# Two attention stages with results stored whole to DRAM and loaded as full rows, an interleaved job order, a wide first router, and a reordered capacity router

## The diff under test

Both attentions store all 128 rows of a group's result to DRAM instead of the four rows of sums, load the sums from there, and load the head rows from there into an array without gaps; the inverse sums come back by one transfer for a group instead of four. The head attention's output product takes one array of 128 full rows for a batch where it took four arrays with gaps, and its normalisation runs once per batch; its result buffers fall from 7 to 4. Maxima pairs are taken from one running list: an extra one before each projection or output, and one left out at a later step. The first router's weights are loaded in the normalisation before it, its logits are made with the experts as output rows (four batches at partitions 0, 32, 64 and 96) and transposed. The capacity layer makes all logits first, turns the rows between the limits, does most of the fallback products after the limits, and has GpSimd make three of the five weighted tables.

```diff
# both attentions (head attention shown)
-    sums1 = nc.dram_tensor("sums1", [NGR, HG, T], F32).ap()
+    sums1 = nc.dram_tensor("sums1", [NGR, 128, T], F32).ap()
-                sp.dma_start(sums1[n], o[n % NOB][8:128:32, :]).then_inc(sums_stored, 16)
+                sp.dma_start(sums1[n], o[n % NOB][:, :]).then_inc(sums_stored, 16)
                 sp.wait_ge(sums_stored, 16 * (n + 1))
...
-                sp.dma_start(flat[n % 2][:, :], sums1[n].rearrange("j (x t) -> (j x) t", x=32)).then_inc(flat_loaded, 16)
+                sp.dma_start(flat[n % 2][:, :], sums1[n, 8:128:32].rearrange("j (x t) -> j x t", x=32)).then_inc(flat_loaded, 16)
...
-                for j in range(HG):
-                    sp.dma_start(inv[n % 2][32 * j:32 * j + 32, :], inv1[n, j].partition_broadcast(32)).then_inc(inv_loaded, 16)
+                if n:
+                    sp.wait_ge(o_packed, 16 * n)
+                at = 32 * (n % NG)
+                sp.dma_start(inv[n // NG % 2][at:at + 32, :], inv1[n].unsqueeze(1).broadcast_to([HG, 8, T])).then_inc(inv_loaded, 16)
+                sp.dma_start(packed[n // NG % 2][at:at + 32, :], sums1[n].rearrange("(j r) t -> j r t", r=32)[:, 0:8, :]).then_inc(o_packed, 16)
# head attention: output and order
-    NB, PR, NBUF, NOB, NLOAD, MIX = 3, 4, 4, 7, 12, 16
+    NB, PR, NBUF, NOB, NLOAD, MIX = 3, 4, 4, 4, 12, 16
+            SKIP.add(((b - 1) * NG + k // 4, (5, 7, 13, 15)[k % 4]))
+        SKIP |= {((b + 1) * NG + g, i) for g in (2, 3) for i in (5,)}
-                for g in range(g0, g1):
-                    last = pe.matmul(ps_st[item[key] % 2][:, 0, :], Wo[:, g, :], o[(b * NG + g) % NOB][:, c * CH:(c + 1) * CH],
-                                     start=(g == 0), stop=(g == NG - 1))
+                pe.matmul(to[:, 0, :], Wo[:, 0, :], packed[b % 2][:, c * CH:(c + 1) * CH], start=True, stop=True).then_inc(st_ready, 1)
...
                     scores(n, i, 1)
-                    if not follows:
-                        maxima(n + s // NPAIR, s % NPAIR)
+                    if not follows and (n, i) not in SKIP:
+                        next_maxima()
                     if n + i:
                         values(n if i else n - 1, (i - 1) % NI)
+                    next_maxima()
                     if key and key[0] == "out":
-                        output(key, 0, NG // 2)
+                        output(key)
+                        next_maxima()
                     elif key:
                         product(key)
-                    maxima(n + (s + 1) // NPAIR, (s + 1) % NPAIR)
-                    if key and key[0] == "out":
-                        output(key, NG // 2, NG)
+                        next_maxima()
# first router
-            pe.wait_ge(loaded, 16 * NLOAD)
-            for t in range(NT):
-                last = pe.matmul(ps[:, t, :], src[:, t * 128:(t + 1) * 128], Wg[:, :], start=True, stop=True)
+            pe.wait_ge(loaded, 16 * W.count)
+            for c in range(2):
+                for b in range(B):
+                    last = pe.matmul(ps_x[32 * b:32 * b + 32, c, :], Wg[:, :], src[:, batch(b, c)], start=True, stop=True)
+                last.then_inc(made_across, 1)
+            for k in range(NT // B):
+                if k % 4 == 0:
+                    pe.wait_ge(kept_across, k // 4 + 1)
+                last = pe.transpose(ps[:, k, :], across[:, k * 128:(k + 1) * 128], S.ident[:, :])
...
-                    rmsnorm(nc, S, S.hT, xn, "ln2", "rms2")
+                    rmsnorm(nc, S, S.hT, xn, "ln2", "rms2", lambda sp: load_route_weights(sp, S, A))
# capacity layer, TensorE
-            for q in range(NT // 4):
-                last = row_group(q)
+            for i in range(NT):
+                last = pe.matmul(ps_y[0][:, i * X:(i + 1) * X], S.hT[:, i:N:NT], Wr[:, :], start=True, stop=True)
             last.then_inc(routed, 1)
             pe.wait_ge(fb_loaded, 32)
             up(0, 0)
             up(0, 1)
-            pe.wait_ge(rows_kept, NT // 4)
+            row_group(0)
+            row_group(1)
+            for e in range(X):
+                limit_of(e)
+                if e + 2 < NT // 4:
+                    row_group(e + 2)
             up(1, 0)
             up(1, 1)
             pe.wait_ge(chain, 1)
             fb_down(0, 0)
-            limit_of(0)
             fb_down(0, 1)
...
+            pe.wait_ge(based, 1)
+            for k in range(1, 4):
+                up(k + 1, 0)
+                up(k + 1, 1)
+                fb_down(k, 0)
+                fb_down(k, 1)
             for q in range(NBLK):
                 invert(q)
# capacity layer, GpSimd
+            pool.wait_ge(matched, 1)
+            for v in range(2, NV):
+                pool.tensor_tensor(J[:, :, v, :], hot_j[:, :, :], V[:, v, :].unsqueeze(2).broadcast_to([128, KN, ST]), ALU.mult).then_inc(weighted, 1)
```

More of the change, by code:

```diff
@@ L271, in rmsnorm, with _ @@
         block = ctx.enter_context(nc.Block())
+        if issue:
+            @block.sync
+            def _(sp):
+                issue(sp)
         @block.scalar
@@ L737, in spread_sums @@
                 if n:
-                    sp.wait_ge(o_packed, 16 * HG * n)
-                for j in range(HG):
[L740 to L744, removed]
+                    sp.wait_ge(o_packed, 16 * n)
+                    sp.wait_ge(inv_loaded, 16 * n)
+                at = 64 * (n % 2)
+                sp.dma_start(inv[n // 2 % 2][at:at + 64, :], inv0[n].unsqueeze(1).broadcast_to([HG, R, T])).then_inc(inv_loaded, 16)
+                sp.dma_start(packed[n // 2 % 3][at:at + 64, :], sums0[n].rearrange("(j r) t -> j r t", r=32)[:, 1:1 + R, :]).then_inc(o_packed, 16)
             place_maxima(0)
@@ L976, in norm @@
                 groups = 2 * w + hi // 64
-                pool.wait_ge(inv_loaded, 16 * HG * groups)
-                pool.wait_ge(o_packed, 16 * HG * groups)
+                pool.wait_ge(inv_loaded, 16 * groups)
+                pool.wait_ge(o_packed, 16 * groups)
                 pool.tensor_tensor(packed[w % 3][0:hi, cols], packed[w % 3][0:hi, cols], inv[w % 2][0:hi, cols], ALU.mult).then_inc(normed, 1)
@@ L1121, in head_attention @@
     LEAD, TURNS, INVERT_AT = 8, (6, 14), 8
-    NB, PR, NBUF, NOB, NLOAD, MIX = 3, 4, 4, 7, 12, 16
+    NB, PR, NBUF, NOB, NLOAD, MIX = 3, 4, 4, 4, 12, 16
     PROJECT = [(x, c) for x in ("ka", "ct", "x", "y") for c in range(2)]
-    AT = {}
+    AT, SKIP = {}, set()
     for b in range(1, B):
@@ L1160, in head_attention @@
         o = [sb(f"o{i}", [128, T]) for i in range(NOB)]
+        packed = [sb(f"packed{i}", [128, T]) for i in range(2)]
         inv = [sb(f"inv{i}", [128, T]) for i in range(2)]
@@ L1182, in head_attention @@
         inv_stored, inv_loaded, normed, joined = sem("inv_stored"), sem("inv_loaded"), sem("normed"), sem("joined")
+        o_packed = sem("o_packed")
         block = ctx.enter_context(nc.Block())
@@ L1211, in spread_sums @@
                 sp.wait_ge(inv_stored, 16 * (n + 1))
-                if n >= 2:
-                    sp.wait_ge(normed, 2 * (n - 1))
-                for j in range(HG):
-                    sp.dma_start(inv[n % 2][32 * j:32 * j + 32, :], inv1[n, j].partition_broadcast(32)).then_inc(inv_loaded, 16)
+                if n >= 2 * NG:
+                    sp.wait_ge(normed, 2 * (n // NG - 1))
+                    sp.wait_ge(consumed, item["out", n // NG - 2, 1] + 1)
+                if n:
+                    sp.wait_ge(o_packed, 16 * n)
+                at = 32 * (n % NG)
+                sp.dma_start(inv[n // NG % 2][at:at + 32, :], inv1[n].unsqueeze(1).broadcast_to([HG, 8, T])).then_inc(inv_loaded, 16)
+                sp.dma_start(packed[n // NG % 2][at:at + 32, :], sums1[n].rearrange("(j r) t -> j r t", r=32)[:, 0:8, :]).then_inc(o_packed, 16)
             place_maxima(0, 0)
@@ L1257, in product, with output @@
                 last.then_inc(st_ready, 1)
-            def output(key, g0, g1):
+            def output(key):
                 _, b, c = key
-                if g0 == 0:
-                    free_slot(item[key])
-                    pe.wait_ge(normed, 2 * NG * (b + 1))
-                for g in range(g0, g1):
-                    last = pe.matmul(ps_st[item[key] % 2][:, 0, :], Wo[:, g, :], o[(b * NG + g) % NOB][:, c * CH:(c + 1) * CH],
-                                     start=(g == 0), stop=(g == NG - 1))
-                if g1 == NG:
-                    last.then_inc(st_ready, 1)
+                to = free_slot(item[key])
+                pe.wait_ge(normed, 2 * (b + 1))
+                pe.matmul(to[:, 0, :], Wo[:, 0, :], packed[b % 2][:, c * CH:(c + 1) * CH], start=True, stop=True).then_inc(st_ready, 1)
             def maxima(n, u):
-                if n >= NGR:
-                    return
                 if u == 0:
@@ L1331, in spread_last_sums, with out_last @@
                   .then_inc(spread_last, 1)
[L1333 to L1342, removed]
+            def out_last(c, last):
+                cols = slice(c * CH, (c + 1) * CH)
```

(103 more changed lines are left out.)

48 lines of the change are left out of this document (14 added, 34 removed).

## What the kernel has to compute

```python
# layer 0: causal attention, 16 heads, values of width 32
att = softmax(where(mask, q @ k.T / sqrt(64), -inf));  y = att @ v;  x = x + y @ Wo
# layer 0: router of the gated experts
logits = rmsnorm(x) @ Wgate + expert_bias              # 8 experts
topk_p, topk_i = top_k(softmax(logits), 2);  topk_p = topk_p / sum(topk_p)
# layer 1: attention over all keys, 16 heads of width 8
attn = softmax(query @ key.T / 12);  out = (attn @ value) @ Wo_w + Wo_b
# layer 1: experts with capacity 320
logits = xf @ Wr;  scores, experts = top_k(softmax(logits), 2)
for e in range(8):
    eligible = (experts == e).any(-1) & ~fb_mask;  rank = cumsum(eligible) - 1
    keep = eligible & (rank < CAP);  fb_mask |= eligible & ~keep     # these take the fallback y_fb
    y[idx(keep)] += w_e * (gelu(xf[idx] @ W1[e] + b1[e]) @ W2[e] + b2[e])
```

## The kernel as it stood

| what | value |
|---|---|
| time, median of 3 | 2147.85 us (2146.82 to 2149.98) |
| profiled execution, its own time | 2157.23 us |
| its span in the trace | 2155.4 us |
| busy: PE, DVE, ACT, POOL | 86%, 68%, 52%, 30% |
| DMA share of 16 engines, hardware queue | 10.8% |
| 512 KB from zeroed memory to rows, issue to landing | 4.9 us |
| 128 KB of inverse sums, issue to landing | 2.7 us |

### Its profile

How to read it: one execution, slowest core, us unless ns; L and a number is a source line. 1 busy time by engine, 2 the same in 40 slices (tenths; PEclk the granted TensorE clock), 3 DMA queues, 4 the chain that set the end, 5 groups by cost and what they waited for, 6 DMA issues and landing times. The chain is left out here.

```text
span 2155.4 us, 33041 instructions
## 1 busy us (share of the span) xinstructions
PE 1844.5 (86%) x12115; PEld 675.2 (31%) x12115; DVE 1467.7 (68%) x3100; ACT 1111.0 (52%) x1383; POOL 651.5 (30%) x790
## 2 busy tenths in 40 slices
PE   7455899999999999998599868888888888887888
PEld 3123333333333333332433312112211211113556
DVE  5864666667666666763244588998998899973533
ACT  4302245444445444444224258878777778774422
POOL 0032454634544455412115012303412511010052
PEclk9776699999999999999599879999999999998889
DMA  4000001000000001000121001102101111003114
GB/s 126 0 1 1 1 2 22 12 12 12 12 12 13 12 12 22 12 12 12 23 104 65 15 21 55 43 32 68 52 29 37 51 57 36 27 22 110 52 33 134
DMA packets 59333, 74.14 MB, mean 34 GB/s; under 512 B 24468, under 2 KB 40980, under 8 KB 59044
## 3 DMA queue, kind: packets, MB, share of 16 engines
q1 hardware_dynamic: 57604, 68.35, 10.8%
q0 software_dynamic: 1280, 2.62, 0.4%
q10 hardware_dynamic: 288, 1.05, 0.1%
HBM read 46.22 MB, written 16.98 MB: 29 GB/s over the span
## 5 line engine op out<-in xcount | busy, mean ns | idle before, releaser
L1568 DVE TENSOR_REDUCE h_m_half<-h_ps_max 128x1 f32<-128x512 f32 x1024 | 635.4, 682 | 62.5 <-PE h_ps_max L1282 60.0
L1454 ACT ACTIVATE h_P<-h_ps_st 128x1024 f32<-128x1024 f32 x512 | 496.9, 1022 | 89.9 <-PE h_ps_st L1298 87.0
L940 ACT ACTIVATE l_P<-l_ps_st 128x1024 f32<-128x1024 f32 (+3 forms) x384 | 306.9, 809 | 291.6 <-PE l_ps_st L819 290.6
L819 PE MATMUL l_ps_st<-l_Q,l_K 64*128 64x512 f32 (+3 forms) x1536 | 330.5, 510 | 0.1
L1018 DVE CUSTOM_DVE_ANT_0 l_masked<-l_ps_t,l_mask 128x384 bf16<-128x384 f32 (+3 forms) x512 | 230.3, 487 | 79.5 <-PE l_ps_t L777 77.9
L1282 PE MATMUL h_ps_max<-h_K,h_Q 48*128 48x512 bf16 x1024 | 204.1, 394 | 91.9 <-DVE h_m_half L1568 90.2
L1308 PE MATMUL h_ps_o<-h_P,h_V 128*9 128x512 f32 x2048 | 268.4, 596 | 0.7 <-ACT h_P L1454 0.5
L1021 DVE TENSOR_REDUCE l_m_half<-l_ps_t 128x1 f32<-128x512 f32 x256 | 164.7, 685 | 97.0 <-PE l_ps_t L777 96.9
L989 POOL TENSOR_SCALAR_AFFINE_SELECT l_P<-l_P 128x256 f32<-128x256 f32 x256 | 103.4, 409 | 384.4 <-ACT l_P L940 383.9
L1298 PE MATMUL h_ps_st<-h_Q,h_K 51*128 51x512 bf16 x1024 | 169.0, 381 | 10.2 <-ACT h_P L1454 3.5
L1282 PEld LDWEIGHTS h_ps_max<-h_K,h_Q 48*128 48x128 bf16 x1024 | 50.3, 93 | 397.3 <-DVE h_m_half L1568 374.9
(11 more groups left out here) (381 smaller groups left out, 2300.1 us busy)
## 6 DMA issues: line engine op xcount, KB each, us to landing
h_inv<-inverse_sums SPq DMA_DIRECT2D x60, 128.0 KB, 2.7
y_rows<-zero SPq DMA_DIRECT2D x8, 512.0 KB, 4.9
h_b<-h_a SPq DMA_DIRECT2D x32, 128.0 KB, 2.0
c_W<-in_W SPq DMA_DIRECT2D x16, 256.0 KB, 6.0
c_back<-y_rows SPq DMA_DIRECT2D x16, 256.0 KB, 5.3
l_packed<-l_o SPq DMA_DIRECT2D x60, 64.0 KB
l_inv<-inverse_sums SPq DMA_DIRECT2D x60, 64.0 KB
k_parts<-h_parts SPq DMA_DIRECT2D x4, 768.0 KB, 4.4
```

The source lines that it names most:

```text
L819: last = pe.matmul(ps_st[x % 2][:, a, 0:w], K[n // NG % 2][rows, kt * 128:(kt + 1) * 128], Q[n % NQ][rows, c, p, q0 - c * CH:q0 - c * CH + ...
L940: act.activation(P[e % PR][:, :, 0:w], ps_st[slot["s", n, i, p] % 2][:, :, 0:w], ACT.Exp, scale=0.125).then_inc(consumed, 1)
L1454: act.activation(P[e % PR][:, :, :], ps_st[x % 2][:, :, :], ACT.Exp, scale=1.0 / 12.0).then_inc(consumed, 1)
L1568: dve.tensor_reduce(m_half[:, half, 2 * p + a, qt:qt + 1], ps_max[:, t % NB, :], AX.X, ALU.max, negate=True)\
```

## Expected

The prediction took VectorE's maxima reductions to set the head attention's pace. From 2148 us it took 30 (head attention), 14 (first router) and 2 (capacity layer), giving 2102 us, range 2080 to 2126.

## Measured

New time over old: 0.9879, so faster.

The changed kernel takes 2123.87 us (median; 2119.85 to 2125.53), 0.9879 of the time before (95% interval 0.9867 to 0.9891): 24 us less.

A forecast was written before the change was run, and what follows sets the result against it.

The forecast's parts named there:

- Head attention, 30 us expected: Head attention: shorter output product and reordered maxima pairs cut VectorE's 60.0 us of waiting for maxima matmuls by 30 us.
- the stores and packed loads ride on the DMA queues: Head attention: whole stores to DRAM, 512 KB instead of 16, and packed loads have most of about 40 us to land.
- half of the 60 us: Head attention: only 30 us of VectorE's 60.0 us wait counted, as TensorE is itself busy 38.4 to 38.8 of 44 us.
- The way to the other side: Head attention queue: waiting 4.9 us per whole store delays maxima rows, 3 us in each of 30 groups; about 2190 us; slower 0.06.
- The first router, 14 us expected: First router: 8.1 us load wait goes, and 13.9 us of passes become about 8; 14 us counted.
- The capacity layer, 2 us expected: Capacity layer: 9.9 us wait for VectorE's table goes, but fallback products delay the inversion and TensorE idles at limits; 2 us.

## Looking back

### Why the prediction was right in direction and nearly twice too large

**The main cause of the outcome.** Of the 24 us, the first router gave 12.9 (with it put back alone the kernel took 2136.78 us instead of 2123.87) and the capacity layer about 4 (put back alone: 2127.80; in the traces it takes 155.1 us instead of 159.6). The head attention gave about 6, though about 29 us of idle time went. The rest was given back to a new wait: TensorE stood 18.4 us for the maxima rows, because two loads of a new form, the inverse sums and the packed result rows, slowed the transfers queued behind them. With the two loads moved behind the maxima rows the kernel took 2104.24 us and that wait fell to 1.4 us; with their outermost dimension changed from 4 to 8, at the same place, it took 2106.46 us and the wait was 7.7. So these two loads, in that form and at that place, cost 17 to 20 us. That the time still fell inside the range, by 2 us, was little more than luck: no term of the sum stood for this loss.

**Head attention, 30 us expected, 6.4 measured.** The step that failed was the sentence that the stores and packed loads ride on the DMA queues with most of a group of 40 us to land. They had that time: the only wait for them, 10.1 us of GpSimd behind the last group, stood at 7.7 us before, for the inverse sums. But what lay behind them in the queue had not: the 768 KB store of query parts landed in 7.1 us instead of 4.1, the loads that need it waited, and the maxima rows behind those came up to 4 us late. The gross gain was sized well: with the two loads moved, the stretch of the reductions took 681.4 us, 25.4 less than before, and VectorE waited 31.4 us for maxima instead of 60.0. Counting half of the 60 us was a judgement from TensorE's own load; that this load is what keeps the other half no run tested. VectorE's waits in front of its reductions, around one output before (start us, us, reductions, [us idle before]):

```profile
1752.75 1.29 DVE L1568 TENSOR_REDUCE h_m_half<-h_ps_max 128x1 f32<-128x512 f32 x2 [1.90 <-PE h_ps_max L1282]
1755.20 1.29 DVE L1568 TENSOR_REDUCE h_m_half<-h_ps_max 128x1 f32<-128x512 f32 x2 [1.17 <-PE h_ps_max L1282]
1757.22 1.29 DVE L1568 TENSOR_REDUCE h_m_half<-h_ps_max 128x1 f32<-128x512 f32 x2 [0.73 <-PE h_ps_max L1282]
```

and in the changed kernel, the waits behind late maxima rows and then an output:

```profile
1733.73 1.29 DVE L1575 TENSOR_REDUCE h_m_half<-h_ps_max 128x1 f32<-128x512 f32 x2 [2.93 <-PE h_ps_max L1284]
1736.12 8.80 DVE L1575 TENSOR_REDUCE h_m_half<-h_ps_max 128x1 f32<-128x512 f32 x14 [1.11 <-PE h_ps_max L1284]
1749.34 6.40 DVE L1575 TENSOR_REDUCE h_m_half<-h_ps_max 128x1 f32<-128x512 f32 x10 [0.44 <-PE h_ps_max L1284]
```

Added up, an output cost 3.80 us of VectorE's time before (1.90 + 1.17 + 0.73) and costs 0.44 now: six times 3.36 is 20 us. A pair of projections went from 2.28 to about 1.57 us: twelve times 0.71 is 9 us. Against these 29 us stand the new waits: 4.0 us here (2.93 + 1.11), 5.1 and 4.1 at the two groups like it, and 1.5 and 2.0 at two more, 17 us. That leaves 12; the trace shows 11 us less waiting for TensorE, of which 6.4 reach the stretch, since VectorE is also 2.5 us longer busy and slightly longer idle for other reasons.

**The way to the other side.** As the strongest way to a slower kernel, about 2190 us, the prediction named the queue's wait for each whole store of 512 KB, which would hold back the maxima rows behind it. It had the right place, the maxima rows in the queue, and the wrong transfer. The whole store, taken at 4.9 us, lands in 2.6. The wait for it in the queue went from 18.9 to 36.3 us in all, but the queue still waits for each of the 32 turns of maxima rows to be made, so it issues none of them late. The harm came from transfers a quarter as large, and showed in the landing.

**The first router, 14 us expected, 12.9 measured.** The prediction counted the 8.1 us of waiting for the router's loads as gone, and about 8 us for the new products, copies and transposes in place of 13.9. The logits end 11.6 us sooner (1044.2 against 1055.8 us at VectorE). The 8.1 us were not all to be had: 4.8 us of change of stage remain. The wide products were better than the 8 us: from 1038.6 to 1044.2 us with copies and transposes. Their sixteen passes of about 1.06 us lie in 3.7 us, so they overlap. The four batches' products go to four groups of output partitions; that this is what lets them overlap was not tested. The two errors, 4.8 us too much and 2.4 us too little, cancel in part.

**The capacity layer, 2 us expected, about 4 measured.** The prediction had TensorE's wait of 9.9 us for VectorE's table go, and most of it come back. The wait went, and 3.2 us of waits at the limits came in its place; that the longer row of products behind the limits took the rest is likely but was not measured. The direct comparison of the two traces, 12.7 us, would have been wrong: 8 us of it were one execution's.

**What stays open.** With the two loads out of the way VectorE still waits 31.4 us for maxima. With 8 outermost in place of 4 TensorE still waits 7.7 us for maxima rows, and 8.1 of the 18.4 us stood where no query parts are stored: which transfers carried the delay there was not followed. The same form of load, 4 heads of 16 rows, stands in the latent attention, where TensorE waits 1.2 us for maxima rows; changing it there was not tried. How much of the slow landing was the packed rows and how much the inverse sums was not separated.

### What to carry to other kernels

A transfer's cost is not only its own landing: look at what is queued behind it, and compare the landing times of transfers that the change does not touch. Merging several small transfers into one can make things worse if the merged form has a small outermost dimension. Where the layout allows, give it a larger one (8 in place of 4 won back 17 us here), or place it behind everything that somebody waits for (20 us). And before reading a gain off two traces, hold the profiled execution's time against the median, stage by stage.

### What the runs showed of the hardware

Two loads of 128 KB with an outermost dimension of 4 on the DRAM side, issued just ahead of a store of 768 KB, raised the store's landing to 7.1 us; four loads of 128 KB from one row each to 32 partitions left it at 4.1 us, the two loads with outermost dimension 8 at 4.7 us, and none ahead at 3.5 to 3.6 us. While the slow store was finishing, the DMA engines were mostly idle. The changed kernel's stretches just after the store's start and before its landing (the last two numbers are DMA share and GB/s):

```profile
1363.00:1364.50 1.50, 1.15 (x12) 0.21 (x10) 1.50 (x3) 1.46 (x2) 0.00 (x0) 1.00 0.94 337
1366.00:1369.00 3.00, 2.62 (x22) 0.64 (x26) 3.00 (x5) 2.47 (x4) 0.00 (x0) 1.00 0.29 107
```

A share of 0.94 falls to 0.29 with the store still not landed. The key loads are in flight in the second stretch too; in the kernel before, in the stretch from 1380 to 1381 us, when the store had landed and only key and query loads ran, the share was 0.23 at 86 GB/s. So little of the store was left to move, and it came slowly. That a few engines held it up fits this; which engines were busy no row shows.

The Trainium skill, DMA: Bandwidth & Descriptors, section "Why a DMA increments its semaphore by 16 and not by 1", gives a rule that would explain the difference: a transfer is spread over the largest number of engines, up to 16, that divides the outermost dimensions of both sides, and these are the lowest-numbered ones. By that rule, as an estimate, the two loads ran on 4 engines, with outermost 8 on 8, and the four loads of before on 16. This case agrees in order, with 7.1, 4.7 and 4.1 us; the number of engines itself no row here shows.
